# Queries by token and output blocks of four leaves in 64-row halves, in a chunked delta-rule kernel

**Profile.** One profiled execution on the slowest core, in us unless ns is written; L12 is line 12 of the kernel. 1 busy time (PEld: TensorE's weight loads), 2 busy tenths in 40 slices (PEclk: granted clock), 3 DMA queues, 4 the chain that ended last, 5 costly groups with the idle time before them and its releaser, 6 DMA issues.

```text
span 666.7 us, 23550 instructions; the slowest of 8 cores (660.2 to 666.7 us)
## 1 busy us (share of the span) xinstructions
PE 610.1 (92%) x9577; PEld 409.5 (61%) x9577; DVE 440.0 (66%) x1157; ACT 294.5 (44%) x910; POOL 391.4 (59%) x477
## 2 busy tenths in 40 slices
PE   9979899878999989999999899999999999999885
PEld 6435444646766667676676666666676666556553
DVE  3698999943665765657556576666657676646596
ACT  3877786755655344444434344434233333231200
POOL 8183955853648487595775967856573938450000
PEclk9999999999999999999999999999999999997999
DMA  7359887787275353363533432324221310470000
GB/s 233 104 147 298 222 280 232 198 245 223 74 210 167 116 190 119 124 211 135 166 129 114 164 122 101 104 91 176 88 90 35 102 50 14 138 230 1 1 0 8
DMA packets 51999, 90.82 MB, mean 136 GB/s; under 512 B 4130, under 2 KB 33699, under 8 KB 49588
## 3 DMA queue, kind: packets, MB, share of 16 engines
q1 hardware_dynamic: 51892, 89.32, 42.0%
HBM read 64.14 MB, written 24.84 MB: 133 GB/s over the span
## 4 chain that ended last, share of the span: by engine, by line
PE 61%; DVE 15%; issue 10%; POOL 8%; ACT 4%; POOLq 0%; DVEq 0%; ACTq 0%
PE ps L926 16%; PE ps L236 8%; PE ps L975 4%; PE ps L921 4%; DVE p_y L323 4%; POOL p_wd L1509 3%; PE ps L938 3%; PE ps L900 3%; PE ps L1154 3%; PE ps L1003 2%; PE ps L943 2%; PE ps L981 2%; POOL p_state L1509 2%; DVE p_zw L1935 2%; DVE p_top L1929 2%
## 5 line engine op out<-in xcount | busy, mean ns | idle before, releaser
L1509 POOL TENSOR_TENSOR p_wd<-p_wd,p_rows 128x128 f32<-128x128 f32 (+2 forms) x95 | 109.2, 1149 | 69.2 <-DVE p_wd L1327 69.2
L1188 ACT ACTIVATE p_rows<-ps 128x128 f32<-128x128 f32 (+1 forms) x128 | 37.7, 295 | 166.6 <-PE ps L900 166.1
L926 PE MATMUL ps<-p_wd,p_gp 32*32 32x128 f32 x2688 | 107.8, 271 | 1.4 <-POOL p_wd L1509 1.3
L236 PE MATMUL ps<-p_xT,p_w 128*128 128x512 f32 (+1 forms) x256 | 94.1, 522 | 2.4 <-DVE p_y L323 2.4
L323 DVE SCALAR_TENSOR_TENSOR p_y<-ps,p_cw,p_y 128x511 f32<-128x511 f32 (+2 forms) x144 | 79.6, 605 | 21.3 <-ACT p_y L266 20.9
L1331 DVE SCALAR_TENSOR_TENSOR p_first<-ps,keep_sc,p_rows 128x128 f32<-128x128 f32 x128 | 44.5, 347 | 65.6 <-PE ps L926 57.6
L926 PEld LDWEIGHTS ps<-p_wd,p_gp 32*32 32x32 f32 x2688 | 70.0, 104 | 15.6 <-issue 11.9
L236 PEld LDWEIGHTS ps<-p_xT,p_w 128*128 128x128 f32 x256 | 46.0, 192 | 51.6 <-issue 45.2
L1509 POOL TENSOR_TENSOR p_state<-p_state,p_decay 128x512 f32<-128x512 f32 x56 | 71.6, 1279 | 0.0
L1509 POOL TENSOR_TENSOR p_ru<-p_rows 128x128 f32<-128x128 f32 x127 | 64.1, 508 | 0.7 <-ACT p_kt L1188 0.7
L1331 DVE SCALAR_TENSOR_TENSOR p_u<-ps,keep_sc,p_ru 128x128 f32<-128x128 f32 x128 | 44.4, 347 | 30.3 <-PE ps L926 28.9
(11 more groups left out here) (206 smaller groups left out, 1208.1 us busy)
## 6 DMA issues: line engine op xcount, KB each, us to landing
p_decay<-scratch_ac SPq DMA_DIRECT2D x14, 1024.0 KB, 4.7
p_ia<-scratch_ia SPq DMA_DIRECT2D x14, 512.0 KB, 3.6
p_ke<-scratch_ke SPq DMA_DIRECT2D x14, 512.0 KB, 4.5
p_w<-wpack SPq DMA_DIRECT2D x13, 512.0 KB, 11.5
p_rows<-scratch_al SPq DMA_DIRECT2D x104, 64.0 KB
scratch_ia<-p_ia SPq DMA_DIRECT2D x2, 2048.0 KB, 10.6
scratch_ke<-p_ke SPq DMA_DIRECT2D x2, 2048.0 KB, 12.3
scratch_ia<-p_ia SPq DMA_DIRECT2D x2, 1792.0 KB, 8.5
```

Of the source, the lines that this page charges most:

```text
L236: mm = nc.tensor.matmul(ps[:, BANK[u], 0:n], w[hg % 2][:, what, k, hh, :], xT[:, k, lo:S], start=(k == 0), stop=(k == KT - 1))
L926: return nc.tensor.matmul(out, lhsT, rhs, start=False, stop=True, skip_group_check=True)
L1188: copy = lambda o, i: nc.scalar.activation(o, i, ACT.Copy)
L1509: mul = lambda o, a, b: nc.gpsimd.tensor_tensor(o, a, b, ALU.mult)
```

**Starting point.**

| what | before |
|---|---|
| time, median of 2 runs | 671.05 us (670.58 to 671.51) |
| the profiled execution | 668.45 us |
| its span, slowest core (core 2) | 666.7 us; all cores 660.2 to 666.7 |
| PE / DVE / ACT / POOL busy | 92% / 66% / 44% / 59% |
| chunk 13, 500.7 to 536.7 us | 36.0 us: PE busy 33.99, DVE 23.81, POOL 22.24 |
| chunk 14, 536.7 to 572.5 us | 35.8 us: PE busy 33.79, DVE 23.73, POOL 22.42 |
| granted PE clock in both | 1.00 |

**Task.**

```python
q = x @ Wq.T
k = x @ Wk.T
v = x @ Wv.T
q = jax.nn.silu(_dwconv_causal(q, qc_w, qc_b, Ss))
...
def step(St, inp):
    kt, qt, vt, at, bt = inp
    Sk = jnp.einsum('bhij,bhj->bhi', St, kt)
    err = Sk - vt
    Sn = at[..., None] * St - (bt[..., None] * err)[..., None] * kt[:, :, None, :]
    ot = jnp.einsum('bhij,bhj->bhi', Sn, qt)
    return (Sn, ot)
...
_, outs = jax.lax.scan(step, S0, (tfirst(k), tfirst(q), tfirst(v), tfirst(a), beta.transpose(1, 0, 2)))
...
x = _layernorm(x + attention(x))
x = _layernorm(x + ffn(x))
```

**Modification.**

- The queries `qq` are kept as [P, groups of heads, token, head in the group] and no longer as [P, head, token]: ScalarE writes them so, and `grams` and `products` read them so.
- For the first four leaves of a chunk (the first three in the last chunk) the block `gq` holds 2 of the 4 groups of heads per row half. `split_out` makes the product in two row tiles of 64 rows with half of the columns each, one into each bank of DP; the masks `mh` and `mq` get two more groups for it. The later leaves stay as they are.
- As both banks are used at once, PE waits for the add of the product before, and the state's four updates are brought to leaves 1, 2, 3 and (after `u`) 3 in the output chunks, from leaves 1, 2, 3 and 4.
- The scaling of the sums into `oa` is taken out of `summed` into `carried_out`, which runs in leaf 5 of the next chunk (leaf 2 in the last chunk). `pq` has a second buffer for it.

```diff
@@ -272,7 +272,7 @@
             if what == Q:
-                ins = nc.scalar.activation(qq[:, h, :], src, ACT.Silu)
+                ins = nc.scalar.activation(qq[:, hg, :, hh], src, ACT.Silu)
             else:
@@ -618,7 +618,8 @@
     gp = [gp0, sb("gp1", [P, pair_at[-1], Y])]
-    sb("unused3", [P, pair_at[-1] * (P - Y)])
+    pq1 = sb("pq1", [P, GROUPS, CHUNK, HG])
+    sb("unused3", [P, pair_at[-1] * (P - Y) - GROUPS * CHUNK * HG])
     state = sb("state", [P, H, P])
@@ -643,11 +644,11 @@
     gq = [sb(f"gq{i}", [P, out_at[-1]]) for i in two]
-    pq, pb = sb("pq", [P, GROUPS, CHUNK, HG]), sb("pb", [P, GROUPS, CHUNK, HG])
+    pq, pb = [sb("pq0", [P, GROUPS, CHUNK, HG]), pq1], sb("pb", [P, GROUPS, CHUNK, HG])
     al, dd, cio, qq, oa, ident, sc, mh, mn, mq = (keep[n] for n in ("al", "dd", "cio", "qq", "oa", "ident", "sc", "mh", "mn", "mq"))
     PK, DP, CT, GB, B6, B7 = (0, 1), (2, 3), 4, 5, 6, 7
-    LATE = 5
+    LATE, CARRIED = 5, 5
     BASE = (B6, B6, CT, CT)
@@ -668,6 +669,22 @@
         return FIRST_OUT <= c < CHUNKS
+
+    def state_at(c):
+
+        return ({1: 0, 2: 1, 3: 2}, {3: 3}) if has_out(c) else ({1: 0, 2: 1, 3: 2, 4: 3}, {})
+
+    def split(c, r):
+
+        return r < (4 if c + 1 < CHUNKS else 3)
+
+    def products_of(c, r):
+
+        return sum(2 if split(c, i) else 1 for i in range(r + 1))
+
+    def half_block(tile, s):
+
+        return tile[:, out_at[s]:out_at[s] + 2 * HG * width[s]].rearrange("p (g t h) -> p g t h", g=2, h=HG)
@@ -913,7 +930,7 @@
                 at = CHUNK * (n - FIRST_OUT)
-                sides.append(lambda q, s: qq[:, HG * q:HG * q + HG, at + LEAF * s:at + CHUNK].rearrange("p h t -> p t h"))
+                sides.append(lambda q, s: flat(qq[:, :, at + LEAF * s:at + CHUNK, :])[:, q])
             for i, side in enumerate(sides):
@@ -976,6 +993,11 @@
                         mm.then_inc(sig["up_mm"], 1)
+
+        def split_out(c, r):
+            for j in two:
+                rws = slice(64 * j, 64 * j + 64)
+                nc.tensor.matmul(ps[:, DP[j], 0:2 * HG * width[r]], u[rws, r, :], flat(half_block(gq[c % 2], r))[rws], start=True, stop=True).then_inc(sig["dpq"], 1)
@@ -1066,18 +1088,28 @@
             if has_out(c):
-                for r in ahead_at(c, l):
-                    if r < 2:
-                        pe.wait_ge(sig["st"], 4 * (c - 1) + r + 3)
-                    if LEAVES * o + r - 1 > 0:
-                        pe.wait_ge(sig["pqadd"], LEAVES * o + r - 1)
-                    ahead_out(c, r, DP[r % 2], 0)
+                def ahead():
+                    for r in ahead_at(c, l):
+                        if r == 0:
+                            pe.wait_ge(sig["st"], 4 * (c - 1) + 4)
+                        read = r if split(c, r) or split(c, r - 1) else r - 1
+                        if LEAVES * o + read > 0:
+                            pe.wait_ge(sig["pqadd"], LEAVES * o + read)
+                        if split(c, r):
+                            split_out(c, r)
+                        else:
+                            ahead_out(c, r, DP[r % 2], 0)
+
+                if not last or l > 3:
+                    ahead()
                 if l in (3, 5):
...
                     pe.wait_ge(sig["st"], 4 * (c - 1) + l - 1)
-                    products((B6,) * GROUPS, lambda h: qq[:, h, CHUNK * o:CHUNK * o + CHUNK], HALVES[l // 4]).then_inc(sig["bsq_mm"], 1)
+                    products((B6,) * GROUPS, lambda h: qq[:, h // HG, CHUNK * o:CHUNK * o + CHUNK, h % HG], HALVES[l // 4]).then_inc(sig["bsq_mm"], 1)
+                if last and l == 3:
+                    ahead()
                 if l == 6:
@@ -1347,12 +1379,13 @@
                 src = ps[:, GB, at:at + HG * width[s]]
-                tile = out_block(gq[par], s)
-                ins = mul(flat(tile[:, :, 0:LEAF]), src[:, 0:X].unsqueeze(1).broadcast_to([P, GROUPS, X]), mq[:, :, :])
+                tile, of = (half_block(gq[par], s), range(GROUPS, GROUPS + 2)) if split(n, s) else (out_block(gq[par], s), range(GROUPS))
+                k, of = len(of), slice(of.start, of.stop)
+                ins = mul(flat(tile[:, :, 0:LEAF]), src[:, 0:X].unsqueeze(1).broadcast_to([P, k, X]), mq[:, of, :])
                 n_t = width[s] - LEAF
                 if n_t:
-                    ins = mul(tile[:, :, LEAF:], src[:, X:].rearrange("p (t h) -> p t h", h=HG).unsqueeze(1).broadcast_to([P, GROUPS, n_t, HG]),
-                              mh[:, :, :].unsqueeze(2).broadcast_to([P, GROUPS, n_t, HG]))
+                    ins = mul(tile[:, :, LEAF:], src[:, X:].rearrange("p (t h) -> p t h", h=HG).unsqueeze(1).broadcast_to([P, k, n_t, HG]),
+                              mh[:, of, :].unsqueeze(2).broadcast_to([P, k, n_t, HG]))
             ins.then_inc(sig["gm"], len(leaves))
@@ -1394,12 +1427,15 @@
             o = c - FIRST_OUT
-            dve.wait_ge(sig["dpq"], LEAVES * o + (r + 1 if r < LATE or c + 1 == CHUNKS else LEAVES))
-            part = flat(pq[:, :, LEAF * r:])
+            dve.wait_ge(sig["dpq"], products_of(FIRST_OUT, LEAVES - 1) * o + products_of(c, r if r < LATE or c + 1 == CHUNKS else LEAVES - 1))
+            part = flat(pq[o % 2][:, :, LEAF * r:])
             src = ps[:, bank, at:at + H * width[r]].rearrange("p (g x) -> p g x", g=GROUPS)
+            if split(c, r):
+                part = part.rearrange("p (b g) x -> p b g x", b=2)
+                src = ps[:, DP[0]:DP[0] + 2, 0:2 * HG * width[r]].rearrange("p b (g x) -> p b g x", g=2)
             if r == 0:
-                if o > 0:
-                    dve.wait_ge(sig["out"], o)
+                if o > 1:
+                    dve.wait_ge(sig["out"], o - 1)
                 ins = nc.vector.tensor_scalar(part, src, 1.0, None, ALU.mult)
@@ -1423,13 +1459,17 @@
+            tile, t = pq[(c - FIRST_OUT) % 2], slice(LEAF * lo, LEAF * hi)
+            add(tile[:, :, t, :], tile[:, :, t, :], pb[:, :, t, :]).then_inc(sig["psum"], 1)
+
+        def carried_out(c, lo, hi):
+
             o = c - FIRST_OUT
             t = slice(LEAF * lo, LEAF * hi)
-            add(pq[:, :, t, :], pq[:, :, t, :], pb[:, :, t, :]).then_inc(sig["psum"], 1)
             dve.wait_ge(sig["psum"], o + (1 if lo == 0 else 2))
...
                 ins = nc.vector.scalar_tensor_tensor(
-                    out=oa[:, o, HG * q:HG * q + HG, t].rearrange("p h t -> p t h"), in0=pq[:, q, t], scalar=1.0 / SCALE,
+                    out=oa[:, o, HG * q:HG * q + HG, t].rearrange("p h t -> p t h"), in0=pq[o % 2][:, q, t], scalar=1.0 / SCALE,
                     in1=cio[:, q, LEAVES * o + lo:LEAVES * o + hi].rearrange("p l t h -> p (l t) h"), op0=ALU.mult, op1=ALU.mult)
@@ -1440,7 +1480,14 @@
                 dve.wait_ge(sig["pb"], o + 1)
-                summed(c, 0, LEAVES).then_inc(sig["out"], 1)
+                summed(c, 0, LEAVES)
+
+        def carried(c, p):
+
+            dve.wait_ge(sig["up_mm"], 4 * (c - 1) + p + 1)
+            dve.wait_ge(sig["sa"], 4 * (c - 1) + 4)
+            part = state[:, 2 * HG * (p // 2) + p % 2:2 * HG * (p // 2 + 1):2, :]
+            sub(part, part, ps[:, DP[p % 2], :].rearrange("p (h i) -> p h i", h=HG)).then_inc(sig["st"], 1)
@@ -1468,18 +1515,16 @@
                     ins.then_inc(sig["found_near"], 1)
-                if c >= 1 and 1 <= l < 5:
-                    p = l - 1
-                    dve.wait_ge(sig["up_mm"], 4 * (c - 1) + p + 1)
-                    dve.wait_ge(sig["sa"], 4 * (c - 1) + 4)
-                    part = state[:, 2 * HG * (p // 2) + p % 2:2 * HG * (p // 2 + 1):2, :]
-                    sub(part, part, ps[:, DP[p % 2], :].rearrange("p (h i) -> p h i", h=HG)).then_inc(sig["st"], 1)
+                if c >= 1 and l in state_at(c)[0]:
+                    carried(c, state_at(c)[0][l])
                 dve.wait_ge(sig["pk2"], m + 1)
...
                 scaled(u[:, l, :], pk, m, ru[:, m % RU, :]).then_inc(sig["u"], 1)
+                if c >= 1 and l in state_at(c)[1]:
+                    carried(c, state_at(c)[1][l])
                 if l == 0 and c >= 1:
@@ -1490,6 +1535,8 @@
                     late(c - 1, l + LATE)
+                if has_out(c - 1) and l == (2 if c + 1 == CHUNKS else CARRIED):
+                    carried_out(c - 1, 0, LEAVES).then_inc(sig["out"], 1)
                 if m + 1 == STEPS:
@@ -1500,9 +1547,11 @@
         summed(CHUNKS - 1, 0, LEAVES - 1)
+        carried_out(CHUNKS - 1, 0, LEAVES - 1)
         outputs(CHUNKS - 1, LEAVES - 1, B6, 0)
         dve.wait_ge(sig["pqadd"], LEAVES * (OUT_CHUNKS - 1) + LEAVES)
-        summed(CHUNKS - 1, LEAVES - 1, LEAVES).then_inc(sig["out"], 1)
+        summed(CHUNKS - 1, LEAVES - 1, LEAVES)
+        carried_out(CHUNKS - 1, LEAVES - 1, LEAVES).then_inc(sig["out"], 1)
@@ -1521,7 +1570,7 @@
             pool.wait_ge(sig["pqadd"], LEAVES * o + r)
-            x = pq[:, :, LEAF * r:]
+            x = pq[o % 2][:, :, LEAF * r:]
             mul(x, x, leaf_decay(al, 8 * c + r, width[r])).then_inc(sig["pqd"], 1)
@@ -1980,8 +2029,8 @@
```

(9 more changed lines are left out.)

**After the run.** Run time went down by 1.2%.

| what | before | after |
|---|---|---|
| time, median | 671.43 us (10 runs) | 662.45 us (11 runs) |
| after / before | | 0.9877, 95% interval 0.9842 to 0.9912 |
| the profiled execution | 668.45 us | 661.97 us |
| its span, slowest core | 666.7 us (core 2) | 660.2 us (core 0) |
| chunk 13, from `first` to `first` | 35.96 us | 33.38 us |

The kernel is 1.2% faster, 0.9 to 1.6% by the interval: some 8 us. The ratio compares the executions in the fast state alone, the medians all of them, so the medians lie 9.0 us apart. In chunk 13 PE works 3.11 us less, and the chunk is 2.58 us shorter.

The account below looks back on a forecast made before the run. PE was taken to bound the output chunks. Savings of 5.6 us (queries), about 6 (halves) and 1.6 (scaling wait) summed to about 13.2 us, less about 1.5, giving 659.3 us, range 655.5 to 665.0.

Parts of the forecast that it names:

- Query products at the price of key products: Output chunks: queries laid out like the keys cost as much, saving 1.4 us per chunk, 5.6 us for four chunks.
- The halves: Output blocks: 512-column block falls from 1.06 to about 0.58 us; four split widths save 1.6 us per chunk, about 6.
- The moved scaling: Leaf 2: PE's 0.81 us wait for `first` behind DVE's scaling goes in chunks 13 and 14, saving 1.6 us.
- a deduction of 1.5 us: About 1.5 us taken off the gain for waits for DVE in leaf 5 and for the single pair of banks.
- The way to a slower kernel: Output chunks: single bank pair makes products wait for adds, some 5 us each, about 678 us; chance over 2% slower 0.02.

**Why the prediction was right, and where its terms were not.**

The forecast was 659.3 us, with a range of 655.5 to 665.0; 662.45 was measured, against 671.43 before. The main cause of the gain is the order in which TensorE reads the queries: with that layout alone the kernel took 0.9907 of the time before, and the changed stages were 6.4 us shorter, of 9.7 us in all. The forecast met its range with three of its terms off, in opposite directions, so its closeness is in part luck.

- **Query products at the price of key products: mechanism right, size read too low.** The step was: from a row's start to the next, the products with queries took 1.02 us and those with keys 0.43, so 0.59 us goes for 240 of a chunk's 576 columns, 1.4 us a chunk and 5.6 us in all. With the layout alone the chunks with outputs before the last were 1.8 to 2.0 us shorter. The rows overlap, and the products behind the queries were held back as well. From the start of the query products to the start of what follows these, 1.83 us passed before (503.98 to 505.81) and 1.01 us with the layout alone, 0.82 us less, and leaf 1 shrank by 0.84. The row's own length says the same: 1.42 against 0.59 us. Leaves 3 and 5 shrank by 0.56 and 0.57, so the saving did go by columns. Over all stages 6.4 us came of it and not the 7.6 of four such chunks, mainly since PE stopped for 1.0 us in chunk 11 on that core, for no cause that the profile names. The row of the kernel before at which the 1.83 us end, timeline of PE, leaf 1:

```profile
505.81 0.42 PE L926 MATMUL ps<-p_u,p_gp 32*32 32x128 f32 x8
```

  The Trainium skill, in "SBUF — State Buffer", "Specifications (TRN2)", says that SBUF is read in lines of 16 bytes and that each crossing to a new line costs; the queries were read 512 bytes apart, and by this rule, too, they should have been dearer than the keys. The trace agrees in direction, with 1.02 us against 0.43. That this rule is the cause was not tried apart from the layout.
- **The halves: PE's part was sized too high, DVE's was left at nothing.** The step was: a block of 512 columns falls from 1.06 to 0.58 us, four widths together save 1.6 us a chunk, the kernel about 6. The block fell to 0.63 us. The narrower ones fell from 0.95, 0.74 and 0.64 us in one piece (from start to next start, with the layout alone) to 0.58, 0.53 and 0.48 (in the changed kernel). That is 1.17 us for the four: pricing them in proportion to their columns was wrong, as half blocks of 160 columns save only 0.16 us. Taking the halves away again cost 3.9 us over all, and 0.84 in chunk 13. Of these 0.84 us, 0.49 came in leaves 1 and 2, where PE has no halved block: DVE masks half the columns there (one such mask took 0.38 us and not 0.61), which the forecast named and booked at nothing. Leaves 3 and 4 gained 0.20 and 0.34 us, where their blocks had become 0.43 and 0.37 shorter, and leaves 5 to 7 together lost 0.19. So less than half of PE's 1.17 us shortened the chunk.
- **Leaf 7 became longer.** In chunk 13 it takes 8.04 us with the layout alone, 8.34 with all but the halves, 8.31 with all but the moved scaling, and 8.45 with the whole change. In chunk 12, where there is no scaling to move yet, it takes 8.05 us without the halves and 8.41 with them. Either part does it: leaf 6 or the leaves before it become shorter, while POOL's work in them stays as long. So leaf 7 now begins just as POOL starts a state multiply, and DVE's product `wd`, of two tiles in SBUF, is held up ahead of `u`. In these kernels `wd` ends about 0.15 us after that multiply each time; this part was read from the traces, not tried. The timeline of DVE after, chunk 13, leaf 7:

```profile
520.86 0.35 DVE L1363 SCALAR_TENSOR_TENSOR p_first<-ps,keep_sc,p_rows 128x128 f32<-128x128 f32 x1 [0.45 <-PE ps L943]
521.13 1.19 DVE L1359 TENSOR_TENSOR p_wd<-p_u,p_rows 128x128 f32<-128x128 f32 x1
522.24 0.34 DVE L1363 SCALAR_TENSOR_TENSOR p_u<-ps,keep_sc,p_ru 128x128 f32<-128x128 f32 x1
```

  And POOL's in the same stretch:

```profile
520.89 1.27 POOL L1558 TENSOR_TENSOR p_state<-p_state,p_decay 128x512 f32<-128x512 f32 x1
```

  In the kernel before, that multiply began 0.63 us ahead of the leaf, the same product took 0.52 us, and PE's wait for the add into `pq` was 0.23 us; now it is 0.64. Leaves 6 and 7 together take 11.71 us before and 11.70 after: what leaf 6 gained is given back.
- **The moved scaling: wrong in sign.** The step was: the wait of 0.81 us behind the scaling in leaf 2 goes, 1.6 us over two chunks, and leaf 5 has room but for part of a deduction of 1.5 us. Leaf 2 did gain, by 1.02 us a chunk, but leaf 5 lost 1.54, in two chunks about twice the whole deduction: its scalings took 2.48 us instead of 1.06. With POOL's state multiply taken out of that leaf they took 1.43, and the leaf was 1.05 us shorter. The forecast had priced the operations by their old place, where POOL was idle. The Trainium skill, in "SBUF — State Buffer", "Who interferes with whom", says that a VectorE instruction with two inputs in SBUF contends with a GpSimd instruction that reads SBUF, and calls the port pair that they share an exclusive lock. The traces agree: the long scaling's successor starts 0.1 us after POOL's multiply ends, while the add into `pq`, which has one input in PSUM, took its usual 0.49 us beside a POOL multiply of 1.81 us. Timelines of DVE and of POOL after, chunk 13, leaf 6:

```profile
519.93 0.49 DVE L1360 TENSOR_TENSOR p_pq<-p_pq,ps 128x320 f32<-128x320 f32 x1 [0.52 <-PE ps L1000]
```

```profile
518.72 1.81 POOL L1558 TENSOR_TENSOR p_wd<-p_wd,p_rows 128x768 f32<-128x768 f32 x1 [0.23 <-DVE p_wd L1359]
```

- **The way to a slower kernel did not come.** The prediction feared that each product would wait for the add before it, as it uses both banks at once, and priced this at 5 us a chunk. This isn't in the trace: with the scaling back in leaf 2, leaves 3 to 6 are all shorter than with the layout alone (3.98, 2.82, 4.41 and 3.64 us against 4.40, 3.16, 4.53 and 3.66).

The sum: 13.2 us was forecast before the deduction of 1.5. The layout gave 0.8 more, the halves about 2 less, and the scaling about 2.6 less (it cost 0.52 us in each of two chunks and had been booked at 1.6 saved). That leaves 9.4, close to the 9.7 us of the stages. The net forecast was 11.7. The whole kernel's ratio makes it 8.3 us of 671, with 5.9 to 10.6 by the interval.

**What to carry to other kernels.**

Read the cost of an operand's layout from its twin: the same products with another operand, side by side in the trace, showed before anything was built that there was a gain, and roughly how large. Take the length from the first of these products to the end of the work behind them, as rows overlap: here 0.59 us seemed to be saved where 0.82 was. Split products save less than their share of columns (0.43 us for the widest and 0.16 for the narrowest here), and what else becomes smaller with them, as DVE's masks, is worth a term of its own. And when work is moved on VectorE, price it by what GpSimd does at the new place: a scaling with both inputs in SBUF took 1443 ns beside a long GpSimd multiply, where 378 is usual.

**What the runs showed that was not expected.**

With POOL's multiply taken from leaf 5 to leaf 6, PE stood idle for up to 1.88 us in leaf 7, and on six of the eight cores its products after that wait ran slow. The windows of core 1 in that kernel, chunk 13, show the granted clock (columns: the window, its us, busy us of PE, PEld, DVE, ACT and POOL, then PEclk, DMA share and GB/s); the first window ends where leaf 7 begins, the second is leaf 7:

```profile
498.50:522.36 23.86, 23.33 (x548) 16.39 (x547) 19.36 (x64) 8.96 (x35) 15.04 (x20) 1.00 0.24 78
522.36:534.84 12.48, 10.22 (x105) 7.39 (x104) 4.92 (x16) 3.13 (x12) 6.76 (x11) 0.73 0.30 107
```

The timeline of PE, same kernel and core, leaf 7:

```profile
526.11 0.90 PE L1162 MATMUL ps<-keep_ident,p_wd 128*128 128x128 f32 x3 [1.87 <-DVE p_pq L1360]
526.80 0.42 PE L1166 MATMUL ps<-keep_ident,p_wd 128*128 128x128 f32 x1
...
528.38 1.97 PE L1025 MATMUL ps<-keep_ident,p_ut 128*128 128x128 f32 x8
```

The eight transposes that take 1.06 us in the changed kernel take 1.97 here, about what half the clock (1.2 and not 2.4 GHz) would make of them. Core 2 had the same wait in the same leaf of the same execution, and its clock stayed up. Its window of leaf 7 and two rows of PE:

```profile
533.80:543.49 9.69, 7.48 (x105) 5.46 (x104) 4.93 (x16) 3.13 (x12) 6.77 (x11) 1.00 0.35 116
```

```profile
537.55 0.55 PE L1162 MATMUL ps<-keep_ident,p_wd 128*128 128x128 f32 x3 [1.88 <-DVE p_pq L1360]
...
538.95 1.06 PE L1025 MATMUL ps<-keep_ident,p_ut 128*128 128x128 f32 x8
```

So the leaf can be taken apart. It takes 8.46 us in the changed kernel on core 2 and 9.69 here, so the edit itself costs 1.2 us. The lower clock adds 2.8 us on core 1 (12.48 us at a mean of 0.73) and 1.2 to 1.5 us on the five cores where the mean was 0.84 or 0.85 (10.93 to 11.22 us); core 7, at 1.00, took 9.59, and in the next chunk its clock fell too. A wait of PE can cost more than its own length, and the same wait cost so much on some cores and not on others; why the clock held on two of them is open.
